# Attention of a vision transformer: the loop over pairs of images, written out for all 64

## The edit

On each of the four engines the call of `rounds` in the attention stage is replaced by a plain Python loop that emits the body 64 times with an integer b. The calls of the bodies, in order and number, are the same. `rounds` itself stays, for the token stage.

```diff
@@ gpsimd
-            rounds(pool, B, 2, 2, body)
+            for b in range(B):
+                body(b, b // 2, b % 2)
@@ tensor
-            rounds(pe, B, 2, 2, body)
+            for b in range(B):
+                body(b, b // 2, b % 2)
             turn(B - 1, 3)
             weigh(B - 1, 1, 2)
             weigh(B - 1, 1, HP)
@@ scalar
-            rounds(act, B, 2, 2, body)
+            for b in range(B):
+                body(b, b // 2, b % 2)
             evict(B - 1, (4, 5))
@@ vector
-            rounds(dve, B, 2, 2, body)
+            for b in range(B):
+                body(b, b // 2, b % 2)
             put(B - 1)
```

## The program it belongs to

```python
q1 = heads(x @ Q1_w.T);  k1 = heads(x @ K1_w.T + K1_b)
q2 = heads(x @ Q2_w.T);  k2 = heads(x @ K2_w.T + K2_b)
v = heads(x @ V_w.T)
a1 = softmax(einsum('bhqd,bhkd->bhqk', q1, k1) / scale)
a2 = softmax(einsum('bhqd,bhkd->bhqk', q2, k2) / scale)
lam = exp(lambda_q1 * lambda_k1) - exp(lambda_q2 * lambda_k2) + LAMBDA_INIT
o = einsum('bhqk,bhkd->bhqd', a1 - lam.reshape(1, H, 1, 1) * a2, v)
...
y = xn.transpose(0, 2, 1) @ out_w.T + out_b      # xn: o, group-normalised (a later stage)
```

## Where the time went without the edit

| | before |
|---|---|
| time, median of 3 runs (lowest to highest) | 1869.47 us (1866.56 to 1872.09) |
| time of the profiled execution | 1868.82 us |
| span of its profile | 1866.8 us |
| busy over the span: TensorE matmul, weight load | 74%, 67% |
| VectorE, ScalarE, GpSimd | 72%, 62%, 59% |
| busy from 500 to 800 us: TensorE matmul, weight load | 300.00, 270.11 us |
| VectorE, ScalarE, GpSimd | 263.54, 275.04, 182.59 us |
| granted TensorE clock from 500 to 800 us | 1.00 |

### Profiler output for the unedited kernel

One profiled execution on the slowest core, in us unless ns is written; L12 is line 12 of the kernel. 1 busy time (PEld: TensorE's weight loads), 2 busy tenths in 40 slices (PEclk: granted clock), 3 DMA queues, 4 the chain that ended last, 5 costly groups with the idle time before them and its releaser, 6 DMA issues. The chain is left out here.

```text
span 1866.8 us, 46387 instructions
## 1 busy us (share of the span) xinstructions
PE 1386.2 (74%) x11735; PEld 1247.9 (67%) x11735; DVE 1337.2 (72%) x4496; ACT 1161.1 (62%) x4619; POOL 1100.4 (59%) x1466
## 2 busy tenths in 40 slices
PE   4876759999999999999999995433334049999600
PEld 3776748998999989898989894433233048888500
DVE  4998937888888888888888886766665513333177
ACT  3566547999999999999999994222111036766400
POOL 2454345656565656565656561487787747777534
PEclk8998968999999999999999998555555569999855
DMA  4101000000000000000000002011111223333276
GB/s 147 60 31 31 1 8 2 1 0 0 0 0 0 0 0 0 0 0 0 0 0 0 0 0 97 18 35 36 37 35 37 61 55 101 102 94 100 69 180 163
DMA packets 70146, 70.10 MB, mean 38 GB/s; under 512 B 12597, under 2 KB 60810, under 8 KB 69952
## 3 DMA queue, kind: packets, MB, share of 16 engines
q1 hardware_dynamic: 46616, 41.57, 8.3%
q0 software_dynamic: 12544, 22.29, 4.0%
q10 hardware_dynamic: 10920, 5.54, 1.2%
HBM read 40.43 MB, written 29.88 MB: 38 GB/s over the span
## 5 line engine op out<-in xcount | busy, mean ns | idle before, releaser
L860 ACT ACTIVATE a_prob<-a_bs,a_nmax 128x169 f32<-128x169 f32 x1408 | 549.1, 436 | 54.6 <-DVE a_nmax L916 54.6
L730 PE MATMUL a_bs<-a_kf,a_qm 128*128 128x169 f32 x2816 | 467.6, 314 | 0.3 <-ACT a_prob L860 0.3
L730 PEld LDWEIGHTS a_bs<-a_kf,a_qm 128*128 128x128 f32 x2816 | 409.0, 190 | 30.4 <-issue 26.9
L949 DVE SCALAR_TENSOR_TENSOR a_att<-a_prob,a_rcp 128x169 f32<-128x169 f32 x704 | 357.6, 560 | 65.1 <-POOL a_prob L674 42.5
L860 ACT ACTIVATION_READ_ACCUMULATOR a_prob<-a_bs,a_nmax 128x1 f32 x1408 | 341.5, 243 | 0.0
L916 DVE TENSOR_REDUCE a_nmax<-a_bs 128x3 f32<-128x507 f32 (+1 forms) x512 | 319.5, 624 | 13.2 <-PE a_bs L730 13.2
L674 POOL TENSOR_SCALAR a_prob<-a_prob,a_rcp 128x169 f32<-128x169 f32 x192 | 76.7, 408 | 347.5 <-DVE a_rcp L929 347.5
L1138 POOL DMA_INDIRECT routed_rows<-r_rows,r_slot x208 | 221.8, 1066 | 72.7 <-issue 71.2
L650 POOL TENSOR_TENSOR a_qm<-a_qf,a_hmask 128x1024 f32<-128x1024 f32 x128 | 253.2, 1978 | 2.5 <-ACT a_qf L834 2.5
L1553 DVE COPY e_wc<-k_weights 128x512 f32 x184 | 80.6, 438 | 197.7 <-PE e_yp L1503 117.4
L1570 POOL DMA_INDIRECT expert_rows<-e_ys,e_xin x184 | 180.6, 981 | 67.6 <-issue 37.4
(11 more groups left out here) (189 smaller groups left out, 2698.1 us busy)
## 6 DMA issues: line engine op xcount, KB each, us to landing
e_xin<-routed_rows SPq DMA_DIRECT2D x184, 64.5 KB, 1.8
c_yin<-expert_rows SPq DMA_DIRECT2D x8, 1352.0 KB
t_raw_p<-in_x_dram SPq DMA_DIRECT2D x16, 338.0 KB
out_dram<-c_res ACTq DMA_DIRECT2D x8, 676.0 KB
t_raw_d<-in_x_dram SPq DMA_DIRECT2D x16, 312.0 KB
k_weights<-in_w_dram SPq DMA_DIRECT2D x1, 4096.0 KB, 12.0
routed_rows<-r_rows,r_slot POOLq DMA_INDIRECT x208, 2.4
expert_rows<-e_ys,e_xin POOLq DMA_INDIRECT x184, 2.2
```

Source lines behind the costliest of these rows:

```text
L730: ins = pe.matmul(bs[n % 4][:, s * NT:(s + 1) * NT], qm[u][:, a, t, :], kf[u][:, a, k0:k0 + NT], start=True, stop=True)
L860: ins = act.activation(prob[:, j, a, s, :], bs[n % 4][:, s * NT:(s + 1) * NT], ACT.Exp, bias=nmax[:, a, t:t + 1], accum_out=rsum[:, a, t:t ...
L949: ins = dve.scalar_tensor_tensor(out=att[:, t // 2, at:at + NT], in0=scaled, scalar=factor, in1=plain, op0=ALU.mult, op1=ALU.add)
```

## On the chip

Change in run time: -0.29%.

| | before | after |
|---|---|---|
| median time of 16 runs | 1870.03 us | 1864.78 us |
| lowest to highest | 1866.24 to 1873.20 us | 1862.12 to 1867.79 us |
| ratio, 95% interval | | 0.9971 (0.9963 to 0.9979) |
| span of the profile | 1866.8 us | 1860.5 us |
| instructions recorded | 46387 | 42543 |

The kernel became 0.29% faster, by 5.25 us. The number of matmuls, activations and copies is the same in both profiles. The 3844 fewer recorded instructions are 4624 fewer that set or add registers or branch, and 780 more that only wait.

A forecast was written before the change was run, and what follows sets the result against it. The prediction took TensorE to bound the attention stage at 13.26 us an image; 1869.5 us less 4.5 us saved over 62 images gave 1865 us, 8 times in 10 between 1858 and 1876 us.

The forecast's parts named there:

- TensorE sets the pace, with a floor of 13.26 us an image: Attention stage: TensorE's weight loads hardly ever wait for another engine; image 1, already written out, takes 13.26 us.
- The pauses of 0.20 us that no engine ends stay: TensorE's weight loads ahead of lines 730 and 717: pauses equally long in written-out image 1 and the loop, so they stay.
- The saving of 62 x 0.07 = 4.5 us, to 1865 us: Attention stage, 62 images: 13.26 us each in place of 13.33 saves 4.5 us, from 1869.5 to 1865 us.
- The saving hangs on the loop's edge, which delays GpSimd's copy in every second image: TensorE's wait at line 705, 5.1 us in 62 images: removed if the loop's edge delays the copy; otherwise time stays near 1869.
- Fetching 64 images of code might cost a pause in each image: Instruction fetch in the attention stage: another 0.21 us TensorE pause per image would add 13 us, giving 1878 us.

## Review

### Why the prediction was right, and its mechanism was not

The main cause of the measured outcome: with the loop, VectorE and GpSimd work out the values they wait for in registers, and the instructions for it lie on the chain VectorE, GpSimd, TensorE. VectorE starts a combine 0.14 us after the factor it waits for, with constants 0.04 us after (medians); GpSimd follows VectorE after 0.17 us, with constants after 0.10. At the end of the chain GpSimd copies an image's tokens, and TensorE waits for the copy ahead of the query projection: 5.83 us in 62 images before, 0.75 after. TensorE's own work for an image takes 13.26 us, and the chain was just slower: 828.30 us for 62 images before, 822.93 after. With everything written out, but VectorE's wait values in registers again, the loss came back without a branch: 828.83 us. With only VectorE and GpSimd written out, and TensorE and ScalarE left in their loops, the stretch took 822.83 us and the kernel 1863.49 us (ratio 0.9966, interval 0.9955 to 0.9978): all of the gain. That GpSimd's part is its register values and not its branch is read from the trace, where its hand-off takes 0.17 us in every image, and was not tried by itself. The two engines' parts are not additive. VectorE alone written out saved 1.97 us of the stretch, and all engines but VectorE 0.06 us; only both together let TensorE's 13.26 us be the limit.

**TensorE sets the pace, with a floor of 13.26 us an image: right.** It was read from an image that the kernel before had already written out. After the change the images take 13.26 to 13.28 us, but for one of 13.32. One image was thin ground, though: cut at the value projection, the image ahead takes 306.17 - 292.38 = 13.79 us before and 304.77 - 290.99 = 13.78 after, with constants in both. Firmer ground was that in the loop every second image takes 13.26 us too.

**The pauses of 0.20 us that no engine ends stay: right.** They are 0.21 and 0.20 us after the change too. They look like the cost of the register waits, and a forecast that had counted them as such would have been ten times too large: from 500 to 1100 us TensorE's weight loads stand so for (18.9 + 8.9 + 7.5 + 7.5) / 45 = 0.95 us an image, or 59 us in 62.

**The saving of 62 x 0.07 = 4.5 us, to 1865 us: right.** 5.25 us came, and 1864.78 us was measured. The stretch itself gave 5.37 us. The forecast's term was too small because its stretch ended with an image that has no projections of a later one to make: from its value projection to its score block 2 it takes 1129.33 - 1120.68 = 8.65 us, where the early image takes 315.96 - 306.17 = 9.79, and these 1.14 us hid as much of the loss.

**The saving hangs on the loop's edge, which delays GpSimd's copy in every second image: this step failed.** The forecast held that if the copy was late for any other reason the time would stay near 1869 us, and gave register values on VectorE and GpSimd no cost. That TensorE waits for that copy was right, but not what delays it: the reason was another, and the time fell all the same. Three runs speak against the edge. With four images to a round on VectorE, and so half the branches, the stretch took 828.53 us; the slowest image then came once in a round, so the edge has a share in which image is slow. With VectorE's branch moved under a wait for GpSimd of 0.61 us, where it adds no standstill, 830.19 us. Without any branch on VectorE, but with its wait values in registers, 828.83 us, and the images still took turns of 13.26 and 13.59 us. The number came out right because it was taken from the difference between written-out and looped images, whatever made it.

**Fetching 64 images of code might cost a pause in each image: it did not.** From 500 to 1100 us 1.12 MB of instructions are fetched where there were none, and a single image shows 0.06 us more.

What stays open is why the images take turns, and how the delays add up to the wait: with VectorE's branch moved the two hand-offs were 0.12 and 0.17 us, no longer than before, and the wait for the copy was 7.71 us. A likely part is the collision of VectorE's first combines of an image with GpSimd's spread of the queries (lines 650 and 949), which could turn a small delay into a larger or smaller one. Before, in the slow image and in the fast one after it:

```profile
691.11 2.89 DVE L949 SCALAR_TENSOR_TENSOR a_att<-a_prob,a_rcp 128x169 f32<-128x169 f32 x3 [0.31 <-DVE a_rcp L936]
691.38 1.99 POOL L650 TENSOR_TENSOR a_qm<-a_qf,a_hmask 128x1024 f32<-128x1024 f32 x1
...
704.47 2.72 DVE L949 SCALAR_TENSOR_TENSOR a_att<-a_prob,a_rcp 128x169 f32<-128x169 f32 x3
705.01 1.99 POOL L650 TENSOR_TENSOR a_qm<-a_qf,a_hmask 128x1024 f32<-128x1024 f32 x1
...
708.84 1.01 DVE L949 SCALAR_TENSOR_TENSOR a_att<-a_prob,a_rcp 128x169 f32<-128x169 f32 x3
```

Three combines take 2.89 or 2.72 us while GpSimd's multiply of 1.99 us runs, and 1.01 us when it does not. The Trainium skill says in "SBUF — State Buffer", section "SBUF: two separate sides", that VectorE, in an operation with two inputs in SBUF, and GpSimd share a pair of ports as an exclusive lock, held for a whole instruction; this case's trace agrees, with 2.72 us against 1.01. Slow and fast images meet the collision alike, and that it makes the turns was argued and not tried. Nor was it tried which of VectorE's several register waits costs most.

### What to carry to other kernels

When a hardware loop's waits take their values from registers, look at the chain of hand-offs between the engines that are close to the limit, not at the branch: here about a tenth of a microsecond at a hand-off stood behind 0.29% of the kernel, and two engines of four carried all of it. A loop that has its first or last rounds written out already holds the experiment: time such a round against those inside the loop, and the saving of writing out the rest can be estimated before it is done (4.5 us here, where the stretch gave 5.37). A pattern with the period of the loop is no proof that the loop's branch makes it. A list of waits can drop short pauses: with VectorE's loop put back alone the wait for the copy appears in it once, and summed over the images it is 5.87 us.

### What the runs showed of the hardware

- A combine on VectorE started 0.03 to 0.04 us (medians and the row shown) after the end of the factor it waits for with constant wait values, and 0.12 to 0.14 us after it with values in registers and a register instruction between the waits. At the top of the loop, with the branch in front, it was 0.31 us in the slow image shown.
- GpSimd's scaling started 0.10 us after VectorE's factor with a constant wait value, and 0.17 us with one in a register.
- Straight-line code on four engines was fetched at 2 GB/s (1.12 MB in 600 us) without a stall that reached TensorE; the loop over pairs fetched nothing in that time.
